# Two experts layers whose rows carry their own slots and whose outputs are written in token order

**Profile.** The page is one execution under the profiler, slowest core; times in us unless marked ns, Lnnn a source line. Parts: engine busy times, 40 slices in busy tenths (PEclk is TensorE's granted clock), DMA queues, the critical chain, the costliest instruction groups (busy, mean ns, idle before and its releaser), DMA issues. The chain is left out here.

```text
span 3656.1 us, 51772 instructions
## 1 busy us (share of the span) xinstructions
PE 2775.9 (76%) x15934; PEld 1873.1 (51%) x15936; DVE 1681.5 (46%) x4084; ACT 1165.7 (32%) x2910; POOL 844.2 (23%) x1074
## 2 busy tenths in 40 slices
PE   6276886522963487988979799797997978979976
PEld 3132333322642455657656586665766656645544
DVE  3396002574325346464464646545464464312226
ACT  3001663110001233433334334342343433643321
POOL 0300000163027132140311414123140321330026
PEclk9577997655555578989889899898988988999998
DMA  2980000001648311010100101011000011442222
GB/s 95 122 193 5 0 0 26 4 23 44 152 113 83 29 54 24 30 35 7 35 18 30 41 1 41 13 35 35 30 12 13 24 24 53 145 128 90 89 85 89
DMA packets 269916, 189.13 MB, mean 52 GB/s; under 512 B 123859, under 2 KB 241379, under 8 KB 269761
## 3 DMA queue, kind: packets, MB, share of 16 engines
q1 hardware_dynamic: 251140, 148.90, 15.6%
q0 software_dynamic: 15360, 31.94, 4.8%
q10 hardware_dynamic: 3264, 6.29, 1.5%
HBM read 127.56 MB, written 69.54 MB: 54 GB/s over the span
## 5 line engine op out<-in xcount | busy, mean ns | idle before, releaser
L1544 PE MATMUL h_pair<-xT,h_w 128*128 128x512 f32 x768 | 358.6, 618 | 12.3 <-DMA h_w<-in_L_attn_Wqkv 12.3
L2010 DVE SCALAR_TENSOR_TENSOR h_kq<-h_pair,l_taps,h_kq 128x1021 f32<-128x1021 f32 (+2 forms) x192 | 245.3, 1281 | 101.4 <-ACT h_kq L1780 96.8
L1994 POOL TENSOR_TENSOR h_temp<-h_temp,h_rms 128x512 f32<-128x512 f32 x64 | 66.5, 1039 | 884.1 <-ACT h_rms L1862 847.2
L1544 PEld LDWEIGHTS h_pair<-xT,h_w 128*128 128x128 f32 x768 | 151.9, 200 | 188.7 <-issue 183.3
L1571 PEld LDWEIGHTS h_pair<-ones,h_temp 128*128 128x128 f32 x1024 | 153.3, 238 | 28.5 <-ACT h_temp L1799 23.8
L1571 PE MATMUL h_pair<-ones,h_temp 128*128 128x1 f32 x1024 | 151.5, 282 | 17.2 <-ACT h_temp L1799 17.2
L1555 PE MATMUL h_pair<-h_w,xT 128*128 128x512 f32 x256 | 132.2, 664 | 16.1 <-DVE h_temp L2010 16.1
L482 PE MATMUL a_sc<-a_qs,a_ks 99*128 x384 | 106.1, 349 | 44.1 <-ACT x_tok L534 17.8
L1693 PE MATMUL h_pair<-h_wo,h_temp 128*128 128x256 f32 x512 | 129.4, 396 | 11.0 <-ACT h_temp L1869 11.0
L1578 PE MATMUL h_pair<-h_kq 128*128 128x256 f32 x512 | 135.7, 428 | 0.0
L2082 DVE SCALAR_TENSOR_TENSOR h_temp<-h_temp,l_gates,h_pair 128x128 f32<-128x128 f32 x224 | 62.9, 343 | 156.7 <-PE h_pair L1670 156.7
(11 more groups left out here) (454 smaller groups left out, 6520.8 us busy)
## 6 DMA issues: line engine op xcount, KB each, us to landing
h_de<-l_into SPq DMA_DIRECT2D x8, 2048.0 KB, 7.6
m_x<-a_zero SPq DMA_DIRECT2D x1, 12288.0 KB
x_xg<-m_x SPq DMA_DIRECT2D x96, 128.0 KB, 2.2
m_y<-x_yo SPq DMA_DIRECT2D x96, 128.0 KB
qk_parts<-a_parts SPq DMA_DIRECT2D x16, 384.0 KB, 3.5
a_qs<-qk_parts SPq DMA_DIRECT2D x12, 512.0 KB, 62.6
a_ks<-qk_parts ACTq DMA_DIRECT2D x12, 512.0 KB, 63.4
e_wg<-in_L_ffn_w_gate SPq DMA_DIRECT2D x16, 384.0 KB, 3.7
```

The costliest lines, as they stand in the source:

```text
L1544: mm = pe.matmul(to[:, a:a + 512], h_.w[:, ty, c, h * DK:(h + 1) * DK], core.xT[:, c, b * T + a:b * T + a + 512], start=(c == 0), stop=(c ...
L1994: pool.tensor_tensor(h_.og, h_.og, spread(h_.rms[:, :], [P, QH, P]), ALU.mult).then_inc(og_ready, 1)
L2010: step = v.scalar_tensor_tensor(out=to[:, d:T], in0=h_.pair[n][:, 0:T - d], scalar=tap(r, ty, h, k), in1=to[:, d:T], op0=ALU.mult, op1=ALU ...
```

**Starting point.**

| what | us |
|---|---|
| median of 3 runs | 3654.49 (3653.78 to 3655.97) |
| the profiled execution's own time | 3657.97 |
| its span | 3656.1 |
| first routing, about | 706 to 880 |
| first experts, about | 880 to 1067 |
| first combining, about | 1067 to 1230 |
| second experts and combining end | about 3536 and 3656 |
| zero writes issued from, last of them issued at | 201.36, 254.57 |
| DMA rate at 220 to 250, while zeros are written | 290 GB/s |

**Reference program.**

```python
# second sublayer: 64 experts, 6 of them per token, at most CAP = 48 tokens per expert
topk_w, topk_ids = _grouped_topk(x @ gate_w, bias)       # sigmoid scores, 4 of 8 groups, top 6
pos = position of the assignment within its expert, in token order
valid = pos < CAP                                        # the rest counts as zero
buf[e, slot] = x[tok]
h = silu(buf @ w_gate) * (buf @ w_up);  out = h @ w_down # F = 96
y = segment_sum(out[se, pos] * valid * w, tok)
shared = silu(x @ ws_gate) * (x @ ws_up) @ ws_down
x = _layernorm(x + y + shared)
# fourth sublayer: 32 experts, 4 per token, none dropped, low-rank weights; I = 176
g = silu(rg @ Ug_e.T @ Cg_e.T);  u = ru @ Uu_e.T @ Cu_e.T
y = sum over e of w_e * ((g * u @ Rd.T) @ Ud_e.T @ Cd_e.T)
sh = shared expert of width 2 * 176, low-rank
x = _layernorm(x + y + sh)
```

**Patch.**

- Rows scattered to the slot buffers get 32 more columns: the token's slot numbers, in the first layer its weights too, and a number from which token and choice follow (row 1,152 bytes instead of 1,024).
- The experts stages compute from these, for each row, its destination (token times choices plus rank of this slot among the token's slots), and GpSimd stores the outputs by indirect DMA in token order. In the first layer the output is weighted while it leaves PSUM.
- The combining stages load each tile as one plain DMA, 6 or 4 rows per token next to each other. In the first, GpSimd adds the first three rows to the last three, and VectorE the rest.
- In the first layer dropped assignments have no slot, so its output buffer (12,288 rows) is zeroed ahead.
- The first routing is unrolled in groups of 2, 3, 3, 4 and 4 tiles, with operations over a whole group, and it computes the shared expert of the first layer (from `xT`, four blocks of 512 tokens). In the second combining the shared expert too is computed with tokens along the free dimension.
- The loops of these stages are unrolled.

```diff
@@ attention0
-                for buf, slots in ((x0buf, SLOTS0), (x1buf, SLOTS1)):
+                for buf, first in ((x0buf, 1), (y0buf, 1), (x1buf, 1)):
+                    flat = buf[first:buf.shape[0], :].rearrange("(p a) d -> p (a d)", p=P)
+                    sp.dma_start(flat.rearrange("p (k z) -> p k z", z=ZC),
+                                 zero[:, :].unsqueeze(1).broadcast_to([P, flat.shape[1] // ZC, ZC])).then_inc(zero_out, 16)
@@ moe0_route
+TILE_GROUPS = [(0, 2), (2, 5), (5, 8), (8, 12), (12, 16)]
+                for n in range(NGR):          # tensor
+                    for k, tile in enumerate(range(*TILE_GROUPS[n])):
+                        for c in range(KC):
+                            mm = pe.matmul(c_ps[n][:, k * E0:(k + 1) * E0], core.xT[:, c, tile * P:(tile + 1) * P],
+                                           gw_sb[:, c, :], start=(c == 0), stop=(c == KC - 1))
+                    mm.then_inc(logits, 1)
+                rank(0)
+                for n in range(1, NGR):
+                    shared_up(n - 1)
+                    rank(n)
+                    shared_down(n - 1)
...
+                for n in range(NGR):          # vector
+                    choose(n)
+                    place(n)
+                    if n >= 1:
+                        shared_gate(n - 1)
+                        shared_add(n - 1)
...
+                for tile in range(NT):        # gpsimd
+                    n = [a <= tile < b for a, b in TILE_GROUPS].index(True)
+                    pool.wait_ge(rows_ready, n + 1)
+                    pool.wait_ge(x_kept, n + 1)
+                    for k in range(K0):
+                        pool.indirect_dma_start(xbuf, bass.IndirectOffsetOnAxis(ap=out_rows[:, tile, k:k + 1], axis=0),
+                                                ext[:, tile, :], None, bounds_check=SLOTS0,
+                                                oob_is_err=False).then_inc(sent, 16)
@@ moe0_experts
+                load(0, 0)
+                sp.dma_start(meta[:, :, :], xbuf[1:SLOTS0 + 1, D:D + 17].rearrange("(e p) d -> p e d", p=CAP)).then_inc(meta_in, 16)
+                load(1, 1)
...
+                pool.wait_ge(dest_ready, 1)
+                for n in range(NI):
+                    for s in S:
+                        pool.wait_ge(oo_ready[s], n + 2)
+                        pool.indirect_dma_start(ybuf, bass.IndirectOffsetOnAxis(ap=dest[:, n * U + s:n * U + s + 1], axis=0),
+                                                oo[n % 2][:, s, :], None, bounds_check=N * K0,
+                                                oob_is_err=False).then_inc(stored[n % 2], 16)
...
+                v.wait_ge(meta_in, 16)        # vector, ahead of the first expert
+                mine = spread(own[:, :], [CAP, E0, 8])
+                link.free(v.tensor_tensor(cmp[0][:, :, :], meta[:, :, 0:8], mine, ALU.is_gt))
+                link.free(v.tensor_tensor(cmp[1][:, :, :], meta[:, :, 0:8], mine, ALU.is_equal))
...
-                            v.tensor_copy(oo[h][:, s, :], o_ps[s % 2][0:CAP, 0:D]).then_inc(oo_ready[s], 1)
+                            v.tensor_scalar(oo[h][:, s, :], o_ps[s % 2][0:CAP, 0:D], w_row[:, e:e + 1], None,
+                                            ALU.mult).then_inc(oo_ready[s], 1)
@@ moe0_combine
+                for tile in range(NT):        # sync
+                    if tile >= Y_BUFS:
+                        sp.wait_ge(half_made, tile - Y_BUFS + 1)
+                    sp.dma_start(rows[tile % Y_BUFS][:, :],
+                                 ybuf[1 + tile * P * K0:1 + (tile + 1) * P * K0, :].rearrange("(p k) d -> p (k d)", k=K0)
+                                 ).then_inc(rows_in[tile % Y_BUFS], 16)
...
+                    pool.tensor_tensor(half[tile % 2][:, :], r[:, 0:3 * D], r[:, 3 * D:6 * D], ALU.add).then_inc(half_made, 1)
...
+                    link(v.tensor_tensor(part[:, 0:D], part[:, 0:D], part[:, D:2 * D], ALU.add))
+                    link(v.tensor_tensor(y, y, part[:, 2 * D:3 * D], ALU.add))
+                    v.tensor_tensor(y, y, part[:, 0:D], ALU.add).then_inc(y_ready, 1)
@@ moe1_experts
+                for i in range(NI):           # gpsimd
+                    ids = xg[i % X_BUFS][:, :, ID1_AT]
+                    pool.wait_ge(x_in[i % X_BUFS], 16 * (i // X_BUFS + 1))
+                    if i >= 2:
+                        pool.wait_ge(dest_made, i - 1)
+                    pool.tensor_scalar(far[:, i % 2, :], ids, 0.0, OUT_OF_RANGE, ALU.is_equal, ALU.mult).then_inc(far_made, 1)
+                    pool.wait_ge(far_made, 2 * i + 1)
+                    pool.tensor_tensor(far[:, i % 2, :], far[:, i % 2, :], ids, ALU.add).then_inc(far_made, 1)
+                    pool.wait_ge(dest_made, i + 1)
                     for g in G:
+                        pool.wait_ge(yo_ready, 2 * i + g + 1)
+                        pool.indirect_dma_start(ybuf, bass.IndirectOffsetOnAxis(ap=dest[:, i % 2, g:g + 1], axis=0),
+                                                yo[i % 2][:, g, :], None, bounds_check=N * K1,
+                                                oob_is_err=False).then_inc(stored[i % 2], 16)
...
+                for i in range(NI + 1):       # vector
+                    if i > 0:
                         for g in G:
+                            v.tensor_copy(ht[g][:, 0, :], ht_ps[g][:, 0:P]).then_inc(ht_ready, 1)
+                            v.tensor_copy(ht[g][0:I1B, 1, :], ht_ps[g][0:I1B, P:2 * P]).then_inc(ht_ready, 1)
+                    if i < NI:
+                        v.tensor_tensor(above[:, i % 2, :, :], xg[i % X_BUFS][:, :, SLOTS1_AT:SLOTS1_AT + K1],
+                                        spread(own[:, 2 * i:2 * i + 2], [P, 2, K1]), ALU.is_gt).then_inc(above_made, 1)
                         for g in G:
+                            v.tensor_tensor(hh[g][:, :], sg[g][:, :], h_ps[g][:, I1:2 * I1], ALU.mult).then_inc(hh_ready, 1)
+                        v.tensor_reduce(rank[:, i % 2, :], above[:, i % 2, :, :], AX, ALU.add).then_inc(rank_made, 1)
+                        v.wait_ge(rank_made, i + 1)
+                        v.wait_ge(far_made, 2 * i + 2)
+                        if i >= 2:
+                            v.wait_ge(stored[i % 2], 32 * (i // 2))
+                        v.tensor_tensor(dest[:, i % 2, :], far[:, i % 2, :], rank[:, i % 2, :], ALU.add).then_inc(dest_made, 1)
@@ moe1_combine
+                def add(tile):                # vector
+                    row, acc = rows[tile % R_BUFS], y[:, tile, :]
+                    v.wait_ge(first_made, tile + 1)
+                    link(v.tensor_tensor(acc, acc, core.x_tok[:, tile, :], ALU.add))
+                    for k in range(1, K1):
+                        link(v.scalar_tensor_tensor(out=acc, in0=row[:, k * D:(k + 1) * D], scalar=route.wk[:, tile, k:k + 1],
+                                                    in1=acc, op0=ALU.mult, op1=ALU.add))
```

More of the change, by code:

```diff
@@ L54 @@
 OUT_OF_RANGE = 1e6
+XW = 288
 H1, DK = 16, 128
@@ L690, in __init__, with moe0_route @@
         self.wk = sb(f"{name}_wk", [P, NT, 8])
-ROUTE_STEPS = 2 * (GRP + 14) + 2 * 3 + 2 * (5 + K0) + 1
-def moe0_route(nc, core, t, route, xbuf):
+TILE_GROUPS = [(0, 2), (2, 5), (5, 8), (8, 12), (12, 16)]
+NGR = len(TILE_GROUPS)
+SLOTS_AT, WEIGHTS_AT, ID_AT = D, D + 8, D + 16
+def moe0_route(nc, core, t, base, xbuf):
     with ExitStack() as ctx:
         sb, ps, sem = buffers(nc, ctx)
[L701 to L724, removed]
@@ new lines, in moe0_route @@
+        out_rows = sb("r_out_rows", [P, NT, 8], U32)
+        sg = [sb(f"r_sg{n}", [F0, 4 * P]) for n in range(2)]
+        ht = [sb(f"r_ht{n}", [F0, 4 * P]) for n in range(2)]
+        c_ps = [ps(f"r_cps{n}", [P, 512]) for n in range(NGR)]
+        gate_ps, up_ps = ps("r_gps", [P, 512]), ps("r_ups", [P, 512])
+        o_ps = ps("r_ops", [P, 512])
+        gate_in, shared_in = sem("r_gate_in"), sem("r_shared_in")
+        first_made, masks_ready, logits, scored, sel_ready, ranked, rows_ready, sent = (
+            sem(f"r_{n}") for n in ("first_made", "masks", "logits", "scored", "sel_ready", "ranked", "rows", "sent"))
@@ new lines, in rank @@
+                def rank(n):
+                    first, last = TILE_GROUPS[n]
+                    w = size(n)
+                    pe.wait_ge(sel_ready, n + 1)
+                    pe.matmul(c_ps[n][:, 0:w * E0], m_ltb[:, :], selb[:, in_group(n), :], start=True, stop=False)
+                    for j in range(first):
+                        pe.matmul(c_ps[n][:, 0:w * E0], onesb[:, :], selb[:, j, :].unsqueeze(1).broadcast_to([P, w, E0]),
+                                  start=False, stop=False)
+                    for j in range(w - 1):
+                        mm = pe.matmul(c_ps[n][:, (j + 1) * E0:w * E0], onesb[:, :],
+                                       selb[:, first + j, :].unsqueeze(1).broadcast_to([P, w - 1 - j, E0]),
+                                       start=False, stop=(j == w - 2))
```

(168 more changed lines are left out.)

716 lines of the change are left out of this document (294 added, 422 removed).

**After the run.** New time over old: 0.9741, so faster.

| | before | after |
|---|---|---|
| median, us | 3655.23 (3653.78 to 3660.86, 4 runs) | 3561.41 (3559.48 to 3564.31, 4 runs) |
| ratio to before | 1 | 0.9741, 95% interval 0.9724 to 0.9758 |
| span of the profiled execution, us | 3656.1 | 3557.8 |

The account below looks back on a forecast made before the run. The prediction took GpSimd to bound both combinings and the first routing, and TensorE both experts stages. Its terms, -23 + 8 - 94 + 22 - 36 = -123 us, gave 3531 us, range 3495 to 3568.

Parts of the forecast that it names:

- the first combining: Combining stage of the first experts layer: plain loads replace gathers, 163 us falls to about 70, 94 us go.
- The first routing: Routing of the first experts layer: stays bound by 96 scatters, loses seven pauses between tile pairs; about 23 us go.
- The added zeros: Zeroing of the first layer's output buffer: 14.6 MB, 50 us more on a queue free until 335 us; costs nothing.
- The first experts: Experts stage of the first layer: the meta load of 3,072 short pieces and its work delay first outputs; 8 us more.
- The second experts: Experts stage of the second layer: a pass of 5.85 us grows to 6.3 to 6.6; 48 passes lose about 22 us.
- the ring: Second experts, each pass: evacuation, two indirect stores, two small GpSimd operations, destination, next PSUM copies; 6.3 to 6.6 us.
- The second combining: Last stage: falls from 120 us to about 84, bound by VectorE at 4.5 us a tile; 36 us go.
- The way to the other side: Second experts' passes grow 3 us more, first combining's plain loads stay at 79 GB/s: some 3730 us; chance of slower 0.03.

**Why the prediction was right in its sum, and where its steps missed.**

The forecast was 3531 us with a range of 3495 to 3568, faster; measured were 3561.41, 0.9741 of before. It lay inside the range, 30 us above the forecast, because misses of both signs partly cancelled; the steps below give them.

**The main cause.** The gain comes from the first combining, where 96 indirect gathers were replaced by 16 plain loads. Before, GpSimd issued one gather after another, each 0.95 us and a gap of 0.30 us, for 138 us of the stage. It went from 172.9 to 69.7 us, which is more than the whole measured gain. Two kernels that both make the first addition on VectorE and differ in little but gathers or plain loads show it: with gathers the stage took 142.3 us against 65.9 and the kernel 3637.6 against 3563.6. The pace was GpSimd's and not the transfers': the gathers landed 2.7 us after their issue there and 7.8 in the kernel before (medians), and in both one followed another every 1.25 us. The rival, that moving the shared expert out of the stage freed it, is worth little: the kernel before, with the shared expert left out of the stage, still took 169.3 us there. Index copies between the gathers (17 us) and a longer tail behind them (13 us) were also shed, and about 4 us were lost again to GpSimd's part in the additions. The forecast for this step was 94 us, from 163 to about 70. The 70 was right. The 163 ended with the stage's last work at about 1230 us and left out the pause at the barrier behind it: 7.05 us on ScalarE before, 0.75 after. In the two kernels compared above it was 6.1 and 0.75 us. So 6 of the 9 us above the forecast belong to the gathers as well.

**The first routing** was forecast 23 us shorter because the seven pauses of 4.2 to 4.5 us between pairs of tiles would go while 96 scatters at 1.28 us stayed. It became 22.7 us shorter. The stretch of the scatters shrank by 26.3 us, the first scatter came 5.0 us later into the stage, and the end was 1.4 us shorter. The VectorE work and the shared expert did stay below the scatters: GpSimd issued them without a pause between groups.

**The added zeros** were forecast to cost nothing, since their queue was free until the row maxima are stored. They were issued until 300.3 us, the maxima at 330.7, and TensorE waited 17.1 us for those, against 17.0 before.

**The first experts** lost 13.2 us instead of 8. The load of the slot numbers and weights landed 9.3 us after its issue, and the first product began 16.3 us after the stage's first load, where it was 8.8 us before: 7.5 us, near the forecast. The forecast left out the end of the stage: behind the last indirect store 8.1 us pass until the next stage, behind the last plain store it was 3.5 us.

**The second experts** are the step that missed most: +39.0 us where +22 was forecast. The mechanism was the forecast one, a ring from output evacuation over two stores, two small GpSimd operations and the destination to VectorE's next copies. Its pass, forecast at 6.3 to 6.6 us, measured 6.5. But the sum set 22 us for 48 passes, 0.46 each, the low end of its own range; the 47 steps between the first and the last pair took 307.0 us against 274.5, 32.5 us more. It again left out the end of the stage: from the last store to the next stage's first matmul 10.1 us passed where it was 4.0 before, although the last indirect stores landed after 2.1 us. With the two small operations issued ahead of the stores, and nothing else changed, the ring opens, the stage takes 281.9 us instead of 328.2, and the kernel 3513.0 us. So the ring itself costs 46 us, with the lower TensorE clock that came with it, half as much as the whole kernel gained. The forecast priced it against the old pass of 5.85 us; the unrolled stage without the ring runs one in 5.5.

**The second combining** was forecast to be bound by VectorE at 4.5 us a tile and to lose 36 us; it lost 17.5. VectorE's own work is below that (about 16 us for four tiles), but a block of four tiles takes 20 to 21 us, because TensorE's 15.6 us of work and VectorE's are not fully overlapped, and the first addition comes 24.9 us after the stage's first matmul. It is an open end: with another order, down matmuls right behind the up ones and the gate products spread between the additions, the first addition came 10 us earlier and the stage still took 96.2 us. Which order would overlap the two engines fully was not found.

**The way to the other side** was put at some 3730 us, by 3 us more in each of 48 passes and by plain loads no faster than the gathers at 79 GB/s. These terms add up to more: 144 us, and 12.6 MB at 79 GB/s are 159 us and not 70, which gives about 3765. Neither happened. The first combining moved 183 GB/s, and waits for the stores' landing show only with the ring open, 14.5 us over the whole stage.

Together: 17, 18.5 and 5 us less gained than forecast in three stages, 9 us more in the first combining, and 7 us less time in stretches that the change does not touch give a profiled execution 25 us above the forecast's sum; the medians are 30 us above it. That the 7 us of untouched stretches and the 6 us at the barrier fell on the good side was luck.

**What to carry to other kernels.**

Rows gathered by indirect DMA cost GpSimd 1.25 us for each 128 here, whether they landed after 2.7 or after 7.8 us. Where the producer can write each row where the consumer wants it, the gathers become plain loads, and the price moves to stores, which can hide behind a stage that another engine binds. Count the ends of stages too: here they were some 5 to 6 us longer where GpSimd had issued indirect DMAs than where plain ones were used. When work is put on an idle engine, look for what stands behind it in program order: here two operations of 0.2 us behind two stores closed a ring through four engines and cost half as much as the change had won, and moving them ahead took one edit. An operation given to GpSimd beside a busy VectorE can cost VectorE more than it takes over; try it once on VectorE alone before keeping the split.

**What the runs showed of the hardware.**

GpSimd's additions held up two kinds of VectorE operations. A 128x256 float32 addition with both inputs in SBUF took 1.5 us while GpSimd's 128x768 addition ran, and 0.42 us with GpSimd quiet. A 128x4 `tensor_scalar`, whose only tensor input is in SBUF, took 1.26 us beside that addition and 0.17 without it, and four of 128x256 in a row took 2.35 us against 1.38. The norm's statistics, with one input, took 0.43 and 0.18 us in both cases. The Trainium skill, SBUF — State Buffer, section "Who interferes with whom", says that a VectorE instruction with two SBUF inputs contends with a GpSimd instruction that reads SBUF, and that one with at most one SBUF input, outside the two-port performance modes, does not. For the additions and the statistics the traces agree; the long `tensor_scalar` shows that a single input was not enough to stay clear, and no trace here shows in which mode it ran.

The granted clock of TensorE was lower where short pauses recurred in the second experts: 0.90 over the stage with the ring, where TensorE waited 36 us in all for VectorE's copies, and 0.99 (nearly all of it at 2.4 GHz) with the ring open and the same matmuls. The same up matmuls, 384 of them, had a mean of 371 ns in the one and 341 ns in the other. In the first experts it stayed at 0.50 (1.2 GHz) throughout, although TensorE was busy 161 of 190 us.

A barrier took longer behind GpSimd's indirect DMAs. ScalarE's pause between the first combining and the next stage was 7.05, 6.98 and 6.11 us in three kernels that gather there, and 0.75 us in the four that read with plain loads. What GpSimd does in that time the traces do not show.
